# The order of transposes and y products in an attention round

## The diff under test

Within a round, the entry ("t", 0, 1) moves ahead of ("y", 3), and ("t", 1, 0) ahead of ("y", 5). The order from ("t", 0, 0) on was t00, y3, t01, y4, t02, y5, t10, y6, t11, t12, y7; it becomes t00, t01, y3, y4, t02, t10, y5, y6, t11, t12, y7. ScalarE and VectorE follow the same list; which of them stores which result stays as it was.

```diff
             ORDER = [("s", 0, 0), ("s", 0, 1), ("s", 0, 2), ("y", 0), ("s", 1, 0), ("y", 1), ("y", 2), ("s", 1, 1),
-                     ("s", 1, 2), ("t", 0, 0), ("y", 3), ("t", 0, 1), ("y", 4), ("t", 0, 2), ("y", 5), ("t", 1, 0),
+                     ("s", 1, 2), ("t", 0, 0), ("t", 0, 1), ("y", 3), ("y", 4), ("t", 0, 2), ("t", 1, 0), ("y", 5),
                      ("y", 6), ("t", 1, 1), ("t", 1, 2), ("y", 7), ("c", 0), ("c", 1)]
```

## The program it belongs to

```python
q = x @ Wq.T; k = x @ Wk.T
v = (x @ Wv.T).reshape(b, l, h, dh).transpose(0, 2, 1, 3)
scores = jnp.einsum('bld,hd,bsd->bhls', q, mixing, k)      # 8 heads, keys weighted per head
cb = jnp.einsum('bsd,hd->bhs', x, Wb)
probs = softmax((scores + cb[:, :, None, :]) / scale, axis=-1)
ctx = jnp.einsum('bhls,bhsd->bhld', probs, v)
return ctx.transpose(0, 2, 1, 3).reshape(b, l, d) @ Wd.T + bd
```

## Baseline

| | |
|---|---|
| median of 3 runs (lowest to highest) | 1131.06 us (1130.15 to 1134.92) |
| the profiled execution: its own time, its span | 1129.74 us, 1127.9 us |
| busy in the span: TensorE matmuls, weight loads | 1037.1 us (92%), 940.3 us (83%) |
| busy: VectorE, ScalarE, GpSimd | 729.4 us (65%), 643.9 us (57%), 587.3 us (52%) |
| in 350 to 450 us (attention rounds): TensorE, weight loads | 99.43 us, 91.88 us |
| in 350 to 450 us: VectorE, ScalarE, GpSimd | 68.11 us, 71.86 us, 51.48 us |
| granted TensorE clock in 350 to 450 us | 1.00 |

### Its profile

How to read it: one execution, slowest core, us unless ns; L and a number is a source line. 1 busy time by engine, 2 the same in 40 slices (tenths; PEclk the granted TensorE clock), 3 DMA queues, 4 the chain that set the end, 5 groups by cost and what they waited for, 6 DMA issues and landing times. The chain is left out here.

```text
span 1127.9 us, 26101 instructions
## 1 busy us (share of the span) xinstructions
PE 1037.1 (92%) x7208; PEld 940.3 (83%) x7209; DVE 729.4 (65%) x1746; ACT 643.9 (57%) x2219; POOL 587.3 (52%) x624
## 2 busy tenths in 40 slices
PE   7999699999999999999998967799898988989887
PEld 5887589999999999999987956689797888979887
DVE  3555566666666666666653577677776666767566
ACT  2333457777777777777773414356564555646555
POOL 1444335555555555555554460267666665766555
PEclk9999889999999999999997956699999999999999
DMA  8776000000000000000003000224233332333232
GB/s 320 245 247 218 1 1 1 1 0 0 0 0 0 0 0 0 0 0 0 0 1 119 1 1 11 64 91 121 108 114 107 103 119 96 112 108 112 93 113 84
DMA packets 22115, 76.54 MB, mean 68 GB/s; under 512 B 2834, under 2 KB 4498, under 8 KB 21746
## 3 DMA queue, kind: packets, MB, share of 16 engines
q1 hardware_dynamic: 19984, 70.28, 18.6%
q10 hardware_dynamic: 2018, 5.13, 1.2%
HBM read 70.09 MB, written 5.31 MB: 67 GB/s over the span
## 5 line engine op out<-in xcount | busy, mean ns | idle before, releaser
L1158 POOL TENSOR_TENSOR hidden_lo<-hidden,hidden_hi 128x384 fp32r<-128x384 f32 x216 | 236.4, 1096 | 137.0 <-ACT hidden_hi L1270 134.4
L740 ACT ACTIVATE probs<-attn_ps,neg_max 128x144 f32<-128x144 f32 x576 | 209.1, 422 | 45.5 <-DVE neg_max L801 45.5
L1327 DVE TENSOR_TENSOR silu<-silu,gates 128x384 f32<-128x384 f32 x192 | 134.7, 701 | 76.3 <-ACT silu L1256 46.9
L1270 ACT ACTIVATE hidden_hi<-hidden 128x384 fp32r<-128x384 f32 x216 | 113.2, 524 | 86.5 <-DVE hidden L1299 81.4
L1256 ACT ACTIVATE silu<-g_ps 128x384 f32<-128x384 f32 x216 | 105.0, 486 | 78.7 <-PE g_ps L1198 77.6
L740 ACT ACTIVATION_READ_ACCUMULATOR probs<-attn_ps,neg_max 128x1 f32 x576 | 143.3, 249 | 0.0
L639 PE MATMUL attn_ps<-xn,y 128*128 (+1 forms) x1024 | 141.7, 287 | 0.0
L1299 DVE TENSOR_TENSOR hidden<-silu,u_ps 128x384 f32<-128x384 f32 x216 | 119.6, 554 | 33.1 <-PE u_ps L1198 8.0
L639 PEld LDWEIGHTS attn_ps<-xn,y 128*128 128x128 f32 x1024 | 135.2, 191 | 3.1
L584 POOL TENSOR_TENSOR probs<-probs,inv_sum 128x1152 f32<-128x1152 f32 x64 | 135.2, 2113 | 0.0
L582 POOL TENSOR_TENSOR rest<-probs,inv_sum 128x144 f32<-128x144 f32 x64 | 27.6, 432 | 182.3 <-DVE inv_sum L781 182.3
(11 more groups left out here) (172 smaller groups left out, 2501.0 us busy)
## 6 DMA issues: line engine op xcount, KB each, us to landing
gates<-gates_dram SPq DMA_DIRECT2D x96, 384.0 KB, 3.9
patches<-xp SPq DMA_DIRECT2D x32, 858.0 KB, 4.6
out<-resid ACTq DMA_DIRECT2D x6, 768.0 KB, 3.6
gu_raw<-egu_t SPq DMA_DIRECT2D x1, 2176.0 KB, 9.1
down_raw<-ed_t SPq DMA_DIRECT2D x1, 1088.0 KB, 11.4
gates_dram<-gate_t_sb SPq DMA_DIRECT2D x6, 96.0 KB, 2.2
wt_sb<-w_tok SPq DMA_DIRECT2D x1, 384.0 KB, 3.7
posb<-pos SPq DMA_DIRECT2D x1, 72.0 KB, 3.5
```

Of the source, the lines that this page charges most:

```text
L740: a = act.activation(probs[:, par, m, t, :], ps[:, 3 * m + g, bass.ts(t % 3, L)], ACT.Exp, bias=neg_max[:, par, m, t:t + 1], accum_out=row ...
L1158: pool.tensor_tensor(hidden_lo[:, s, :], hidden[:, s % 2, :], hidden_hi[:, s, :].bitcast(F32), ALU.subtract).then_inc(hidden_split, 1)
L1270: act.activation(hidden_hi[:, s, :], hidden[:, s % 2, :], ACT.Identity).then_inc(hidden_high, 1)
L1327: dve.tensor_tensor(silu[:, s % 2, :], silu[:, s % 2, :], gates[:, bass.ds(b + s * XC, XC)], ALU.mult).then_inc(gates_free if last else ga ...
```

## Expected

The prediction took each attention round to be closed by TensorE's wait for ScalarE's last exponentials; one y product moved behind it costs 0.40 us in 30 rounds, 12.0 us, so 1131.06 + 12.0 = 1143.1 us, range 1137 to 1148.

## On the chip

The edit cost 1.2% of the run time.

The changed kernel took 1146.01 us in the median of 4 runs (1144.44 to 1148.33), the kernel before 1132.99 us beside it: a ratio of 1.0116, 95% interval 1.0077 to 1.0154, or 13.0 us more. The profiled execution took 1147.26 us, its span 1145.5 us.

The account below looks back on a forecast made before the run.

Parts of the forecast that it names:

- The bound was the wait, not TensorE's 99% of busy time: Attention rounds: transposes ("t", 1, 0) wait for ScalarE's last exponentials, whose score banks they reuse; TensorE idles 0.28 us there.
- the 0.36 us a round: Weight loads of the transposes: 9.4 us lost over 26 rounds, read as the wait returning in every round.
- The price of one y product behind the wait, 0.40 us: Behind the wait in TensorE's order: products 5 and 6 paired cost 0.40 us more than 6 alone, in 30 rounds.
- Nothing downstream absorbs the shift, and nothing starts the exponentials earlier: Rest of the round: no other wait takes up the 0.40 us, and the change doesn't bring the exponentials forward.
- Putting y products 3 and 4 side by side saves 0.09 us: TensorE ahead of the wait: a y product behind another takes 0.40 us, not 0.49; the saving is lost in waiting.
- the rival: At ("t", 1, 0): the gap is TensorE's own issue; cheaper starts save 5.4 us, giving 1125.7 us; chance of faster 0.04.

## Review

### Why the prediction held, and where a step of it missed

**What the change did.** The predicted time was 1143 us with a range of 1137 to 1148; measured were 1146.01 us against 1132.99 us for the kernel before (ratio 1.0116, 1.0077 to 1.0154). The main cause is the y product that moved behind TensorE's wait for the last exponentials: behind that wait two y products now took 0.88 us where one had taken 0.48 us. One round of the attention went from 14.02 to 14.43 us, and thirty rounds make 12.4 us of the 13.0 us.

**The bound was the wait, not TensorE's 99% of busy time: right.** The prediction read a pause of 0.28 us at the first transposes of image 1, which the trace put down to "issue", as the wait for the exponentials, because ScalarE ended 0.11 us before it. The runs bear it out. In an order with both y products, 5 and 6, ahead of the wait the pause was gone and the round took 13.81 us (the kernel 1128.11 us, 0.9951 of the one before). With ScalarE's chain shortened, by leaving out the row sums, the pause was gone in both orders, and the rounds took 13.76 and 13.71 us. One reading on the way was off: the 0.36 us a round, got from 9.4 us over 26 rounds, counts in two longer waits of the one round without y products; the pause of the other rounds is 0.28 us. No term of the sum used it. The Trainium skill, "Perfetto Trace Analysis", section "Optimization Strategy", advises to look at the gaps between slices, find what they wait for, and make that start sooner or complete faster; the trace agrees, with a pause of 0.28 us in a 14.02 us round deciding what a reordering was worth.

**The price of one y product behind the wait, 0.40 us: right.** Measured was 0.41 us a round in the full change (14.43 less 14.02), and the same round, 14.43 us, with only y product 5 moved behind the wait, though that kernel's median was just 7 us above the one before. With only y products 3 and 4 put together, ahead of the wait, the round stayed at 14.03 us and the time within its noise (ratio 1.0031, 0.9995 to 1.0067).

**Nothing downstream absorbs the shift, and nothing starts the exponentials earlier: right.** The two other pauses of TensorE's loads in a round stayed at 4.7 us each over 300 us, and the exponentials began after the same wait for the first maximum, 1.42 us. From the values through scores and exponentials to the first transposes of image 1 the round took 9.80 us before and 9.82 us after; from there to the next values 4.22 and 4.61 us.

**Putting y products 3 and 4 side by side saves 0.09 us, ahead of the wait: wrong.** This step failed. A y product behind another starts its follower after 0.40 us instead of 0.48, but the transposes that stood between them now stand in a row, where a group of four takes 0.45 us instead of 0.35 to the next start. From the first to the third group of transposes of image 0 it took 1.67 us in the old order and 1.68 us with this pair alone changed. The saving lay ahead of a wait and did not touch the forecast, but it made the rival too large. The rival held that the pause was TensorE's own, and that two pairs would then save 2 x 0.09 x 30 = 5.4 us; with the pause removed by leaving out the row sums, the new order's round was 0.05 us shorter than the old one's, 1.4 us in thirty rounds. The same error made the gain expected of the order with both y products ahead of the wait about twice too large: 13.63 us a round was expected, 13.81 measured.

**The base.** The prediction started from 1131.06 us; beside the changed kernel the kernel before gave 1132.99 us. With 12.4 us on that the sum is 1145.4 us, against 1146.01 measured; the 0.6 us left are within the scatter.

### What to carry to other kernels

Where an engine looks full and still has a short pause once in a round, ask whether the pause is a wait that closes a loop through another engine. If it is, work moved from ahead of it to behind it adds its own duration to the round, and work moved the other way is gained at most up to the length of the pause: here +0.41 us and -0.21 us a round. Before counting a cheaper switch between kinds of instructions, measure from one start to a later one over the whole stretch that is reordered, since one kind may give back what the other saves.

### What the runs showed of the hardware

- An exponential of 128x144 with a row sum started 0.36 us after the one before it, each followed by a record of the accumulator; without the sum six took 1.74 us, about 0.27 us from start to start ((1.74 - 0.39) / 5). The Trainium skill, "ScalarE: Activation LUTs", section "What ACT_TABLE_LOAD costs", gives about 280 ns + 0.833 ns per element for an activation with a pointer as bias, with an overlap of about 93 ns between neighbours: an estimate of 400 ns for one and 307 ns from start to start. The traces have 422 ns for one with the sum and 386 ns without. From start to start the 0.27 us without the sum is a little less than the page's, and the 0.36 us with it is more.
- Switching between fp32 transposes and the y products' matmuls cost nearly nothing as a whole (1.67 us for a stretch with four such switches, 1.68 us with two): four transposes took 0.45 us ahead of other transposes and 0.35 us ahead of a y product, and a y product 0.40 us behind its like and 0.48 us behind transposes.
- A pause of TensorE of 1.84 or 1.85 us for the last exponentials in round 31, which has no y products to do, was followed by a fall of the granted clock in the traces of four kernels of the five that had it; in the changed kernel it was 0.54 from 600 to 607 us. The kernel before kept 1.00 to the end of that round, which was worth 2.9 us there. In the two kernels without the row sums this pause was 1.03 us, and the clock stayed at 1.00.
